# Edge loads of a four-layer graph network issued by GpSimd in place of SyncE

**Profiler page.** How to read it: one execution, slowest core, us unless ns; L and a number is a source line. 1 busy time by engine, 2 the same in 40 slices (tenths; PEclk the granted TensorE clock), 3 DMA queues, 4 the chain that set the end, 5 groups by cost and what they waited for, 6 DMA issues and landing times.

```text
span 4387.9 us, 58479 instructions
## 1 busy us (share of the span) xinstructions
PE 2833.9 (65%) x16910; PEld 2258.7 (51%) x16911; DVE 3090.4 (70%) x5977; ACT 926.9 (21%) x1630; POOL 2702.5 (62%) x2557
## 2 busy tenths in 40 slices
PE   5997030566777775888666655555377717878877
PEld 3987020454334342888433344444367616758777
DVE  7777972765777775988877769999676586645343
ACT  0221020003555552555443310000011101110000
POOL 7677777887777754766544337777667700007775
PEclk9776555797887886555555555555588855557666
DMA  3000002003766777888899947777521100001110
GB/s 113 6 3 2 2 3 50 11 11 118 275 262 262 263 275 299 298 285 296 330 421 416 394 132 215 215 213 208 137 40 33 23 1 0 0 0 39 18 22 13
DMA packets 195847, 625.44 MB, mean 143 GB/s; under 512 B 83917, under 2 KB 111033, under 8 KB 182585
## 3 DMA queue, kind: packets, MB, share of 16 engines
q0 software_dynamic: 114432, 309.50, 23.5%
q1 hardware_dynamic: 81208, 313.30, 18.8%
HBM read 358.69 MB, written 263.95 MB: 142 GB/s over the span
## 4 chain that ended last, share of the span: by engine, by line
POOL 26%; DVE 24%; PE 20%; issue 15%; DMA 10%; ACT 4%; SPq 0%; POOLq 0%; DVEq 0%; ACTq 0%
POOL rec_dram L842 10%; DMA arena<-z_dram,arena 9%; POOL arena L914 6%; POOL arena L906 5%; PE psum L1550 5%; POOL arena L869 3%; PE psum L1345 3%; PE psum L1228 3%; PE psum L1287 2%; DVE psum L1973 2%; DVE arena L1973 2%; POOL arena L882 2%; ACT psum L955 2%; DVE arena L1990 2%; PE psum L1218 1%
## 5 line engine op out<-in xcount | busy, mean ns | idle before, releaser
L869 POOL DMA_INDIRECT arena<-z_dram,arena x416 | 432.6, 1040 | 351.1 <-DVE arena L2011 151.7
L914 POOL DMA_INDIRECT arena<-x_dram,arena x288 | 315.2, 1094 | 529.4 <-DMA x_dram<-arena 441.9
L882 POOL DMA_INDIRECT arena<-z_dram,arena x416 | 433.9, 1043 | 228.0 <-issue 134.8
L830 POOL DMA_INDIRECT arena<-in_x_dram,arena x392 | 447.9, 1143 | 125.4 <-issue 119.1
L842 POOL DMA_INDIRECT rec_dram<-arena x392 | 430.4, 1098 | 145.3 <-issue 127.2
L855 POOL DMA_INDIRECT msg_dram<-arena x392 | 394.3, 1006 | 166.5 <-issue 113.4
L1501 PE MATMUL psum<-arena 128*128 128x224 bf16 x3648 | 399.4, 273 | 39.3 <-DVE arena L2138 39.2
L1501 PEld LDWEIGHTS psum<-arena 128*128 128x128 bf16 x3648 | 370.2, 102 | 66.3 <-DVE arena L2138 45.5
L1462 PE MATMUL psum<-arena 128*128 128x32 f32 x832 | 188.1, 402 | 295.4 <-DVE arena L1985 295.4
L1462 PEld LDWEIGHTS psum<-arena 128*128 128x128 f32 x832 | 181.4, 330 | 304.1 <-issue 304.1
L1345 PE MATMUL psum<-arena 64*128 64x512 f32 (+1 forms) x1000 | 292.0, 613 | 48.9 <-ACT arena L1025 33.1
(11 more groups left out here) (299 smaller groups left out, 6495.9 us busy)
## 6 DMA issues: line engine op xcount, KB each, us to landing
z_dram<-arena SPq DMA_DIRECT2D x100, 1600.0 KB, 5.6
z_dram<-arena SPq DMA_DIRECT2D x100, 800.0 KB, 15.1
arena<-key_dram SPq DMA_DIRECT2D x60, 512.0 KB, 5.5
arena<-z_dram,arena POOLq DMA_INDIRECT x832
arena<-x_dram,arena POOLq DMA_INDIRECT x528, 2.5
msg_dram<-arena SPq DMA_DIRECT2D x17, 416.0 KB
arena<-msg_dram SPq DMA_DIRECT2D x1, 7072.0 KB, 21.4
arena<-in_x_dram,arena POOLq DMA_INDIRECT x392, 2.5
```

The lines of the kernel that those rows point to most:

```text
L830: pool.indirect_dma_start(xr[c % XR][:, t, 0:D], None, x, bass.IndirectOffsetOnAxis(key_s[:, c * CH + t:c * CH + t + 1], 0), bounds_check= ...
L869: pool.indirect_dma_start(g_ring[r % 2][:, j, :], None, z2_dram, bass.IndirectOffsetOnAxis(idx_of[:, at:at + 1], 0))\
L882: pool.indirect_dma_start(g3_ring[r % 2][:, j, :], None, z3_dram, bass.IndirectOffsetOnAxis(idx_of[:, at:at + 1], 0))\
L914: pool.indirect_dma_start(xs[:, t, :], None, x3_dram, bass.IndirectOffsetOnAxis(src_d_i[:, t:t + 1], 0), bounds_check=NP - 1, oob_is_err=F ...
```

**Timings so far.**

- median of 3 runs: 4381.62 us (4377.85 to 4390.11)
- the profiled execution: 4390.11 us, span 4387.9 us
- TensorE busy: 2833.9 us, 65%
- VectorE busy: 3090.4 us, 70%
- ScalarE busy: 926.9 us, 21%
- GpSimd busy: 2702.5 us, 62%
- node rows fetched by GpSimd (L830): 392 at 1143 ns
- records scattered by GpSimd (L842): 392 at 1098 ns
- messages scattered by GpSimd (L855): 392 at 1006 ns

**Computes.**

```python
def _L0_gnn_ref(node_attr, edge_index, edge_sh, edge_feat, W1, b1, W2, b2, si_w0, si_w1):
...
    h = jax.nn.relu(edge_feat @ W1 + b1)
    w = (h @ W2 + b2).reshape(e, 4, MUL, MUL)
...
    m0 = ALPHA * (jnp.einsum('ei,eio->eo', s_e * sh0[:, None], w_000) + C110 * jnp.einsum('eim,em,eio->eo', v_e, sh1, w_110))
    m1 = ALPHA * (jnp.einsum('ei,em,eio->eom', s_e, sh1, w_011) + jnp.einsum('eim,eio->eom', v_e * sh0[:, None, None], w_101))
    out0 = jax.ops.segment_sum(m0, dst, num_segments=n)
...
        def spline_conv(x, row, col, basis, idx, W, b):
            z = jnp.einsum('ni,kio->nko', x, W).reshape(N * K, Fout)
            gathered = z[col[:, None] * K + idx]
            msg = jnp.einsum('es,eso->eo', basis, gathered)
            out = jax.ops.segment_sum(msg, row, num_segments=N)
...
    x = _layernorm(x + _L0_gnn_ref(x, edge_index, edge_attr_4, edge_attr_32, ...), axis=-1)
    x = _layernorm(x + _L1_gnn_ref(x, edge_index, edge_attr_3, ...), axis=-1)
    x = _layernorm(x + _L2_gnn_ref(x, edge_index, ...), axis=-1)
    x = _layernorm(x + _L3_gnn_ref(x, L3_gnn_eps, src, dst), axis=-1)
```

**Change tried.** The 14 edge loads, with the extra ones for the tail of 80 edges, are issued by GpSimd instead of SyncE. The first two stand ahead of its first fetches of node rows. The load of chunk c+2 stands ahead of the scatters of chunk c, behind a wait until all 7 groups of chunk c have their messages; for chunk 2 the fetches for eight further chunks stand ahead of that. Buffers, sizes and semaphores are as before. The helpers that placed the loads among SyncE's table stores go.

```diff
--- before.py
+++ after.py
@@ -548,17 +548,6 @@
             k = -(-n * late // (len(UNITS) - 2))
             return EARLY * GPC + k if 0 <= n and k < late and k * (len(UNITS) - 2) // late == n else None
 
-        def unit_of(g):
-
-            return [n for n in range(-1, len(UNITS)) if group_after(n) == g][0]
-
-        def loads_before(w, a0):
-
-            stores = [2 * KS * v + 2 * b + 3 for v in range(NW) for b in range(CELLS)]
-            k = w * CELLS + a0
-            return [c + 2 for c in range(EARLY, NCH - 2)
-                    if len([n for n in stores if n < unit_of(GPC * (c + 1) - 1) + 3]) == k]
-
         def half_entries(half):
 
             return slice(0, 3 * KS) if half == 0 else slice(3 * KS, KS * KS)
@@ -649,24 +638,6 @@
                     .then_inc(s.keys_loaded, 16)
                 sp.dma_start(kint[k][0:TAIL, EC:EC + 1], keys[P * EC:E].rearrange("(p c) -> p c", c=1))\
                     .then_inc(s.keys_loaded, 16)
-            flat32 = edge_attr_32[0:P * EC, :].rearrange("(p c) f -> p (c f)", c=EC)
-            flat4 = edge_attr_4[0:P * EC, :].rearrange("(p c) f -> p (c f)", c=EC)
-
-            def load_edges(c):
-
-                whole = min(CH, EC - c * CH)
-                loaded = s.ef_loaded[c % 2]
-                flat_ea = ea[c % 2].rearrange("p t f -> p (t f)")
-                if c >= 2:
-                    sp.wait_ge(s.msg_ready, GPC * (c - 1))
-                sp.dma_start(ef[c % 2][:, 0:whole * D], flat32[:, c * CH * D:(c * CH + whole) * D]).then_inc(loaded, 16)
-                sp.dma_start(flat_ea[:, 0:whole * 4], flat4[:, c * CH * 4:(c * CH + whole) * 4]).then_inc(loaded, 16)
-                if whole < CH:
-                    sp.dma_start(ef[c % 2][0:TAIL, whole * D:(whole + 1) * D], edge_attr_32[P * EC:E, :])\
-                        .then_inc(loaded, 16)
-                    sp.dma_start(flat_ea[0:TAIL, whole * 4:(whole + 1) * 4], edge_attr_4[P * EC:E, :])\
-                        .then_inc(loaded, 16)
-
             sp.dma_start(ea3[:, 0:EC, :], edge_attr_3[0:P * EC, :].rearrange("(p c) f -> p c f", c=EC))\
                 .then_inc(s.small_loaded, 16)
             sp.dma_start(ea3[0:TAIL, EC, :], edge_attr_3[P * EC:E, :]).then_inc(s.small_loaded, 16)
@@ -701,8 +672,6 @@
                     sp.dma_start(flat[:, at:at + ZF], zfill[:, 0:ZF]).then_inc(s.zero_stored, 16)
 
 
-            for c in range(2):
-                load_edges(c)
             sp.wait_ge(s.rec_sent, 16 * TO)
             sp.dma_start(rec.rearrange("p t f -> p (t f)"), rec_dram.rearrange("(p t) f -> p (t f)", t=TS))\
                 .then_inc(s.recs_loaded, 16)
@@ -719,8 +688,6 @@
                 k = a * KS * KS + at // HID
                 sp.dma_start(zw2[g * HID:(g + 1) * HID, col:col + m].rearrange("i (k o) -> i k o", o=HID),
                              stn2_w[k:k + m // HID].rearrange("k i o -> i k o")).then_inc(s.zw_loaded, 16)
-            for c in range(2, EARLY + 2):
-                load_edges(c)
             sp.wait_ge(s.look_kept, 1)
             for k in range(3):
                 rows = key_dram[k * TS:(k + 1) * TS, :]
@@ -730,8 +697,6 @@
             tab2 = z2_dram.rearrange("(w p a q) f -> w p a (q f)", p=P, a=CELLS, q=KS * KS)
             for w in range(NW):
                 for a0 in range(CELLS):
-                    for c in loads_before(w, a0):
-                        load_edges(c)
                     sp.wait_ge(s.z2_act0, KS * w + a0 + 2)
                     sp.wait_ge(s.z2_act1, 2 * w + upper_by_act(a0 + 1))
                     sp.wait_ge(s.z2_dve, 3 * w + a0 + 2 - upper_by_act(a0 + 1))
@@ -824,6 +789,9 @@
 
             pool.wait_ge(s.keys_loaded, 64)
             pool.wait_ge(s.cleared, 1)
+            flat32 = edge_attr_32[0:P * EC, :].rearrange("(p c) f -> p (c f)", c=EC)
+            flat4 = edge_attr_4[0:P * EC, :].rearrange("(p c) f -> p (c f)", c=EC)
+
             def fetch_x(c):
 
                 for t in range(CH):
@@ -831,6 +799,21 @@
                                             bass.IndirectOffsetOnAxis(key_s[:, c * CH + t:c * CH + t + 1], 0),
                                             bounds_check=N - 1, oob_is_err=False).then_inc(s.x_fetched[c % XR], 16)
 
+            def load_edges(c):
+
+                whole = min(CH, EC - c * CH)
+                loaded = s.ef_loaded[c % 2]
+                flat_ea = ea[c % 2].rearrange("p t f -> p (t f)")
+                pool.dma_start(ef[c % 2][:, 0:whole * D], flat32[:, c * CH * D:(c * CH + whole) * D]).then_inc(loaded, 16)
+                pool.dma_start(flat_ea[:, 0:whole * 4], flat4[:, c * CH * 4:(c * CH + whole) * 4]).then_inc(loaded, 16)
+                if whole < CH:
+                    pool.dma_start(ef[c % 2][0:TAIL, whole * D:(whole + 1) * D], edge_attr_32[P * EC:E, :])\
+                        .then_inc(loaded, 16)
+                    pool.dma_start(flat_ea[0:TAIL, whole * 4:(whole + 1) * 4], edge_attr_4[P * EC:E, :])\
+                        .then_inc(loaded, 16)
+
+            load_edges(0)
+            load_edges(1)
             for c in range(XR0):
                 fetch_x(c)
 
@@ -849,6 +832,9 @@
                     pool.wait_ge(s.ranks_ready, 1)
                     for k in range(XR0, XR):
                         fetch_x(k)
+                if c + 2 < NCH:
+                    pool.wait_ge(s.msg_ready, GPC * (c + 1))
+                    load_edges(c + 2)
                 for t in range(CH):
                     if t % G == 0:
                         pool.wait_ge(s.msg_ready, GPC * c + t // G + 1)
```

**Outcome.** New time over old: 1.0108, so slower.

The kernel takes 4430.53 us (median of 4 runs, 4427.04 to 4431.97) against 4381.35 us before: 49.2 us slower, ratio 1.0108 with a 95% interval of 1.0091 to 1.0126. Its profiled execution took 4416.43 us (span 4414.7), the lowest of its own, while that of the kernel before (4390.11) was the highest of its own. So the two spans differ by 26.8 us only. Of the missing 22, most lies ahead of the change's reach: the last record scatter, which ends the sorting of the edges, starts at 699.6 us here and at 716.5 before, and its start varies between these two values over the five profiles of this study, whatever issues the loads. Times within the two profiles are therefore compared from the last record scatter on.

What follows compares the result with a forecast made beforehand. The prediction took TensorE's in-order stage from about 1034 to 1709 us as the bound, held up by loads late in GpSimd's queue. It summed 4381.6 + 65 = 4447 us, range 4418 to 4472.

Steps and rivals of the forecast that it cites:

- GpSimd was further behind than TensorE had slack: At chunk 7's load: 34 us from issue at 1263.4 to TensorE's turn; GpSimd through with work ahead only at 1348.2.
- The size of the delay of chunk 7's load: In GpSimd's queue, twelve issues take 16 us; chunk 7's load lands by 1369, 72 us after TensorE wanted it.
- chunk 7's load is the peak: Table stage: loads for chunks 4 to 6 late by less, GpSimd catches up behind chunk 6; this peak reaches the end.
- What is won back behind the peak: After chunk 7, TensorE, VectorE and the stores may win back a little, so 65 of the 72 us were taken.
- no engine makes up a stall later: Stage from about 1034 to 1709 us: no engine is idle enough there to make up a stall later.
- the earlier load of chunk 2 gains up to 16 us, which the late loads eat: Table stage starts up to about 16 us earlier, but GpSimd's backlog does not move, so later waits eat it.
- the rival that gain and loss add up: Rival for the run with only chunks 4 to 13's loads on GpSimd: 4430 + 17 = 4447 us; no chance given.
- The strongest rival: Table stage: table products absorb the late loads, chunk 2's 16 us gain stays, 4366 us; faster was given 0.05.

**Why the prediction was right, and which of its terms were off.**

**The cause of the slowdown** is that the loads for chunks 4 to 7 stand behind a backlog of GpSimd's indirect DMAs, so that TensorE, which takes edge turns and table products in one order, stands for them. In the trace after, it stood 12.1, 13.0, 14.6 and 15.1 us for those four, 54.8 us. With only the order of GpSimd's instructions changed, so that each load left when its buffer was free, the kernel took 4366.1 us in place of 4430.5, and TensorE stood for no load in the table stage.

**That GpSimd was further behind than TensorE had slack** was read from where the two engines stood in the kernel before, and this step held; it decides the sign. The load of chunk 7 left at 1263.4 us, and GpSimd was through with what now stands ahead of it at 1348.2, 85 us later. The slack was put at 34 us, from a turn at 1297.4 us. That reading was one tile off: the turn at 1297.4 is the last of chunk 6, and the first of chunk 7 is at 1306.3, so the slack was 43 us. GpSimd's busy share of 62% does not show the backlog, since the share is an average and the backlog comes from 224 fetches in a row.

**The size of the delay of chunk 7's load** was put at 72 us, and was 48: its first tile was turned 1337.2 - 699.6 = 637.5 us behind the last record scatter's start, against 1306.3 - 716.5 = 589.8 before. Of the 24 us between, 9 are the misread turn. Another 14 are the twelve added issues, which were put at 16 us by the indirect DMAs beside them, 1.0 us with a gap of 0.3. A direct load takes 0.58 to 0.61 us on GpSimd and has no gap ahead of it, so a pair takes 1.2 us and twelve issues take 7. Of the ten ahead of chunk 7's load, which take 6, only 633.4 - 631.7 = 1.7 us is to be seen in its place, as the 392 indirect DMAs from the first fetch behind the early chunks on took 419.8 us in place of 424.2; no run shows why. The last 1 us is the landing, 4.1 us from issue to turn in place of 5.

**That chunk 7's load is the peak** held. The first tiles of chunks 4, 5 and 6 were turned 5 us earlier and 12 and 31 us later than before, by the same comparison. Behind chunk 7's load GpSimd had only 28 scatters ahead of the next one, 36.8 us, and TensorE waited for no later load.

**What is won back behind the peak** was put at 7 us and was 4 in the traces: the delay is 47.7 us at the turn of chunk 7, 46.5 at the end of its messages, and 43.9 at the last message. The step that no engine makes up a stall later held. So 72 less 7, which gave 65 us, became 48 less 4, which is 44 by the traces; the medians give 49. The misread turn and the mis-sized issues erred to the same side and did not cancel; the measured time still lies inside the range from 4418 to 4472.

**That the earlier load of chunk 2 gains up to 16 us, which the late loads eat,** held. With the first four loads alone on GpSimd the kernel was 16.2 us faster (4364.2 us). With the last ten alone it took 4433.4 us, as the whole change did, though its stage began 18 us later. In both the load of chunk 7 leaves by GpSimd's own sequence, 634.8 and 633.4 us behind the last record scatter, so an earlier start of TensorE only makes its waits longer. By the rival that gain and loss add up, the last ten alone would have taken 4447.

**The strongest rival**, that the table products absorb the late loads so that the gain at chunk 2 stays and the time is 4366 us, did not come about; 4366.1 us is what the kernel takes when no load is late.

By the Trainium skill, "DMA: Bandwidth & Descriptors", section "SWDGE vs HWDGE vs iDMA", a plain transfer belongs on the queues of SyncE or ScalarE, and GpSimd's is for transfers that accumulate, cast or are irregular. That the whole change (4430.5 us) is slower than the kernel before (4381.4) agrees, but the 4366.1 us with all loads on GpSimd in time do not: here the issuing engine mattered through what it had in front of the load. The same page, section "Specifications", gives a first byte after about 1 us for GpSimd's path and 0.6 for SyncE's. In the traces the median from issue to landing of edge loads is 4.8 us before and 5.6 after, but 4.6 with all loads on GpSimd in time, so these runs do not show that difference. It would be lost in the 43 us of slack.

**What to carry to other kernels.**

When a DMA is moved to another engine, compare two times at each use: when the consumer wants it, and when the new issuer is through with what stands ahead of it, read from the timeline and not from the busy share. Count the uses of a buffer one by one when you read such a row: one tile too early was worth 9 us here. The largest delay is what reaches the end (here 47.7 us at chunk 7, and 43.9 at the last message), not the sum of the waits (54.8), and a gain made ahead of that point is lost if the issuer's sequence does not start earlier too. If a queue is busy but not full, cut its long runs and put the load where its buffer comes free; here that was worth 64 us with the same number of instructions.

**What the runs showed of the hardware.**

A direct load of 448 KB takes less of GpSimd's time than an indirect DMA of one 128-row tile. From 700 us on it took 0.58 to 0.61 us in the trace after (at the kernel's start up to 0.84), and most indirect ones 0.95 to 1.05, with a gap of 0.30 us ahead of each that the direct ones do not have.

TensorE's granted clock over the stretch with the waits, from 1100 to 1340 us, is 0.70 of full speed. At the same distance behind the last record scatter, from 1117 to 1357 us, it was 0.86 in the kernel before. Windows of TensorE around the wait that ended at 1190.5 us, with time, PE busy, clock, share of DMA and GB/s:

```profile
1170.00:1176.00 6.00, 3.30 (x14) 0.76 0.96 386
1176.00:1188.00 12.00, 1.54 (x6) 0.50 0.49 174
1188.00:1200.00 12.00, 9.27 (x28) 0.50 0.49 185
1200.00:1212.00 12.00, 7.23 (x33) 0.93 0.33 120
```

The clock is at the lower of its two levels, 1.2 GHz, while TensorE stands and for some 10 us after it goes on. That may be part of the 7 us by which the stage grew beyond its waits (61.9 against 54.8); no run tells it apart from the time that ScalarE and VectorE need to get work again after a wait.
